# Second phase of an attention and expert kernel: norm of group 0 ahead of the next softmax, three value units summed by TensorE, scores with the position innermost, no residual additions

## What was changed

The scores are stored with the position innermost (p, t, h, s), and softmax views follow. GpSimd no longer adds the output bias to the residual: the bias comes with the row that is added when the projections are evicted, and VectorE adds the residual from `att` itself. On GpSimd the values of group 0 come ahead of its two score jobs. A third unit of group 0 (TURNED_SUMS) has its eight products summed by TensorE. VectorE makes the norm of group 0 ahead of the softmax of group 1. For groups 1 and 2 ScalarE normalises all four units. The places of BETWEEN and LATE_EXP move, and fewer dummy matmuls stand ahead of the first experts. For the last group the norm, the scaling and the final addition are two fused instructions for each unit, and the output is sent in two halves.

```diff
@@ -301,7 +300,7 @@
 
         def sc4(j):
 
-            return sc[:, j * B * P:(j + 1) * B * P].rearrange("p (t s h) -> p t s h", s=B, h=H)
+            return sc[:, j * B * P:(j + 1) * B * P].rearrange("p (t h s) -> p t s h", s=B, h=H)
 
         def slot_of(ring, k):
             return ring[:, (k % 2) * B * P:(k % 2 + 1) * B * P]
@@ -323,23 +322,20 @@
 
         POOL_VALUES = [[3], [1, 3], [1, 3], [1, 3]]
 
-        TURNED_SUMS = {0: he, 1: zf}
+        TURNED_SUMS = {0: he, 1: zf, 2: hT}
+
+        NORMAL_ACT = [GT // 2, GT, GT, GT // 2]
 
         sums_until = {}
 
-        BETWEEN = {(0, 0): [("turn_values", 1)], (0, 1): [("project", 1)], (0, 4): [("turn_h", 1)],
-                   (0, 5): [("router", 1)], (0, 7): [("turn_onehot", 1)],
-                   (1, 0): [("turn_values", 2)], (1, 1): [("project", 2)], (1, 4): [("turn_h", 2)],
-                   (1, 5): [("router", 2)], (1, 7): [("turn_onehot", 2)],
-                   (2, 0): [("turn_values", 3)], (2, 1): [("project", 3)], (2, 4): [("turn_h", 3)],
-                   (2, 5): [("router", 3)], (2, 7): [("turn_onehot", 3)]}
-
-        LATE_EXP = {(0, 1): 2, (0, 7): 3}
-
-        def ahead(g):
-
-            return g + 1 < GROUPS and ("turn_onehot", g + 1) not in BETWEEN.get((g, E - 1), [])
-
+        BETWEEN = {(0, 4): [("turn_values", 1)], (0, 5): [("project", 1)],
+                   (0, 7): [("turn_h", 1), ("router", 1), ("expert", 1), ("turn_onehot", 1)],
+                   (1, 2): [("turn_values", 2)], (1, 3): [("project", 2)], (1, 5): [("turn_h", 2)],
+                   (1, 6): [("router", 2), ("expert", 2)], (1, 7): [("turn_onehot", 2)],
+                   (2, 2): [("turn_values", 3)], (2, 3): [("project", 3)], (2, 5): [("turn_h", 3)],
+                   (2, 6): [("router", 3), ("expert", 3)], (2, 7): [("turn_onehot", 3)]}
+
+        LATE_EXP = {(0, 6): 2, (1, 1): 3}
 
         NORMAL_Z = {(3, 1): 0, (3, 4): 1, (3, 7): 2}
 
@@ -458,16 +454,19 @@
             for g in range(GROUPS):
 
                 j, b0 = g // 2, GT * (g % 2)
-                if g + 1 < GROUPS:
-                    sp.wait_ge(fin_done, g + 1)
-                else:
-
-                    sp.wait_ge(last_done, GT)
-                sp.dma_start(out[b0:b0 + GT, j * P:(j + 1) * P, :].rearrange("b p c -> p b c"),
-                             zf[:, (g % 2) * GC:(g % 2 + 1) * GC].rearrange("p (b c) -> p b c", c=P))\
-                    .then_inc(out_sent[g % 2], 16)
+                parts = 1 if g + 1 < GROUPS else 2
+                n = GT // parts
+                for k in range(parts):
+                    if g + 1 < GROUPS:
+                        sp.wait_ge(fin_done, g + 1)
+                    else:
+
+                        sp.wait_ge(last_done, n * (k + 1))
+                    at = (g % 2) * GC + k * n * P
+                    sp.dma_start(out[b0 + k * n:b0 + (k + 1) * n, j * P:(j + 1) * P, :].rearrange("b p c -> p b c"),
+                                 zf[:, at:at + n * P].rearrange("p (b c) -> p b c", c=P)).then_inc(out_sent[g % 2], 16)
             for i in range(2):
-                sp.wait_ge(out_sent[i], 16 * GROUPS // 2)
+                sp.wait_ge(out_sent[i], 16 * (GROUPS // 2 + i))
 
 
         @block.gpsimd
@@ -581,9 +580,7 @@
             def scores(i):
                 j, job = POOL_SCORES[i]
                 wait_for_qk(pool, j, job)
-                if i >= 2:
-
-                    pool.wait_ge(score_pool, i - 1)
+                pool.wait_ge(sum_pool, len(POOL_VALUES[0]))
                 slot = free_slot()
                 score_products(nc.gpsimd, slot, j, job, tree_pool)
                 halved[0] += 1
@@ -657,19 +644,14 @@
             scored = 0
             pool.wait_ge(w1_hi_done, 1)
             nc.gpsimd.tensor_tensor(w1_lo[:, :], w1_raw[:, :], w1_hi[:, :].bitcast(F32), ALU.subtract).then_inc(w1_lo_done, 1)
-            residual(0)
+            values(0)
             scores(0)
-            scored = 1
-            values(0)
-            residual(1)
             scores(1)
             scored = 2
             values(1)
+            scale_h(0)
             values(2)
-            scale_h(0)
-            residual(2)
             values(3)
-            residual(3)
             scale_h(1)
             scale_h(2)
             pool.wait_ge(x2n_done, B)
@@ -815,7 +797,7 @@
             def normal_h(g):
 
                 act.wait_ge(dev1_done, 2 * g + 2)
-                for t in range(GT // 2):
+                for t in range(NORMAL_ACT[g]):
                     k, c = g * GT + t, slice(g * GC + t * P, g * GC + t * P + P)
                     nc.scalar.activation(hn[:, c], hn[:, c], ACT.Identity, bias=off1[:, k:k + 1],
                                          scale=dev1[:, k:k + 1]).then_inc(normal1_done, 1)
@@ -855,9 +837,9 @@
 
             softmax_exp(0)
             values_copy(0)
-            softmax_exp(1)
             normal_h(0)
             h_copy(0)
+            softmax_exp(1)
             onehot_copy(0)
             for g in range(GROUPS):
                 for e in range(E):
@@ -1182,8 +1163,7 @@
 
             def softmax(g):
 
-                natural = sc4(g // 2)[:, GT * (g % 2):GT * (g % 2) + GT]
-                by_head = natural.rearrange("p t s h -> p t h s")
+                by_head = sc4(g // 2)[:, GT * (g % 2):GT * (g % 2) + GT].rearrange("p t s h -> p t h s")
                 n = GT * H
                 mx = smx[:, g * n:(g + 1) * n].rearrange("p (t h) -> p t h", h=H)
                 sm = ssm[:, g * n:(g + 1) * n].rearrange("p (t h) -> p t h", h=H)
@@ -1193,15 +1173,15 @@
                 if pool_scores_before(g):
                     dve.wait_ge(score_pool, pool_scores_before(g))
                 st(vec.tensor_reduce(mx, by_head, AX.X, ALU.max))
-                st(vec.tensor_tensor(natural, natural, mx.unsqueeze(2).broadcast_to((P, GT, B, H)), ALU.subtract))
-                return natural, by_head, mx, sm
-
-            def softmax_norm(g, natural, by_head, mx, sm):
+                st(vec.tensor_tensor(by_head, by_head, mx.unsqueeze(3).broadcast_to((P, GT, H, B)), ALU.subtract))
+                return by_head, mx, sm
+
+            def softmax_norm(g, by_head, mx, sm):
                 st = stepper(norm_step, 2 * g)
                 dve.wait_ge(fexp_done, g + 1)
                 st(vec.tensor_reduce(sm, by_head, AX.X, ALU.add))
                 st(vec.reciprocal(mx, sm))
-                vec.tensor_tensor(natural, natural, mx.unsqueeze(2).broadcast_to((P, GT, B, H)),
+                vec.tensor_tensor(by_head, by_head, mx.unsqueeze(3).broadcast_to((P, GT, H, B)),
                                   ALU.mult).then_inc(p_done, 1)
 
             def values(g):
@@ -1244,6 +1223,11 @@
                 base += 2 * GT
                 dve.wait_ge(stat_step, base)
                 mean, var = (aggr.rearrange("p (t k) -> p t k", k=2)[:, :, k] for k in range(2))
+                return base, mean, var
+
+            def row_norm(src, dev, off, done, before, normal, tiles):
+
+                base, mean, var = moments(src)
                 r = rsqrt_half(stepper(stat_step, base), var, LN_EPS)
                 vec.tensor_copy(dev, r).then_inc(done, 1)
                 dve.wait_ge(done, before + 1)
@@ -1252,21 +1236,25 @@
                 norm_steps[0] = base + 2 + 3 * NEWTON
 
                 dve.wait_ge(done, before + 2)
-                for t in range(GT // 2, GT):
+                for t in tiles:
                     vec.tensor_scalar(src[:, t * P:(t + 1) * P], src[:, t * P:(t + 1) * P], dev[:, t:t + 1],
                                       off[:, t:t + 1], ALU.mult, ALU.add).then_inc(normal, 1)
 
             def attention_out(g):
                 h = hn[:, g * GC:(g + 1) * GC]
                 dve.wait_ge(proj_ready, g + 1)
-                dve.wait_ge(resid_done, g + 1)
+                j, b0 = g // 2, GT * (g % 2)
+                dve.wait_ge(ld_att[j], 16)
+                if g % 2:
+                    dve.wait_ge(qkv_done, JT * LAST + j + 1)
                 if g >= 1:
 
                     dve.wait_ge(dev1_done, 2 * g)
-                vec.tensor_tensor(h, pg[1][:, :], resid[:, g * GC:(g + 1) * GC], ALU.add).then_inc(y_done, 1)
+                vec.tensor_tensor(h.rearrange("p (b c) -> p b c", c=P), pg[1][:, :].rearrange("p (b c) -> p b c", c=P),
+                                  att3(j)[:, b0:b0 + GT, QKV:W], ALU.add).then_inc(y_done, 1)
                 dve.wait_ge(y_done, g + 1)
                 k = slice(g * GT, (g + 1) * GT)
-                row_norm(h, dev1[:, k], off1[:, k], dev1_done, 2 * g, normal1_dve)
+                row_norm(h, dev1[:, k], off1[:, k], dev1_done, 2 * g, normal1_dve, range(NORMAL_ACT[g], GT))
 
             def h_low_part(g):
                 dve.wait_ge(hT_hi_done, g + 1)
@@ -1327,22 +1315,30 @@
                 if g >= 1:
                     dve.wait_ge(dev2_done, 2 * g)
                 k = slice(g * GT, (g + 1) * GT)
```

(70 more changed lines are left out.)

## The program it belongs to

```python
def _L0_ffn_ref(x, ...):                     # x: (256, 8, 128), or with the batch first
    qkv = x @ in_proj_w.T + in_proj_b
    q, k, v = jnp.split(qkv, 3, axis=-1)     # 16 heads of 8
    scores = jnp.einsum('tbhd,sbhd->bhts', q, k) * scale
    attn = jax.nn.softmax(scores, axis=-1)
    ctx = jnp.einsum('bhts,sbhd->tbhd', attn, v).reshape(T, B, C)
    attn_out = ctx @ out_w.T + out_b
    h = _layernorm(x + attn_out, ln1_g, ln1_b)
    flat = h.reshape(-1, C)
    logits = flat @ router_w.T + router_b
    probs = jax.nn.softmax(logits, axis=-1)
    _, top_i = jax.lax.top_k(probs, 2)
    assign = jnp.max(top_i, axis=-1)
    for e in range(E):                       # E = 8
        he = jax.nn.gelu(flat @ w1[e].T + b1[e], approximate=False)
        oe = he @ w2[e].T + b2[e]
        out = jnp.where((assign == e)[:, None], oe, out)
    return _layernorm(h + moe_out, ln2_g, ln2_b)
```

## Where the time went without the edit

| | before |
|---|---|
| time, median of 3 (lowest to highest) | 617.26 us (616.61 to 618.84) |
| the profiled execution | 617.76 us, span 616.0 us |
| PE, DVE, ACT, POOL busy in the whole span | 559.2, 502.1, 284.4, 271.9 us |
| 500 to 515 us: PE, DVE, ACT, POOL busy | 13.20, 13.64, 2.96, 8.07 us; PE clock 0.77 |
| 515 to 530 us | 14.91, 13.55, 10.67, 9.94 us; clock 1.00 |
| 545 to 560 us | 14.71, 11.00, 6.63, 12.56 us; clock 1.00 |
| 560 to 575 us | 13.58, 9.85, 3.92, 10.16 us; clock 0.77 |
| 575 to 590 us | 14.43, 10.81, 7.29, 2.55 us; clock 1.00 |

### One profiled run, no edit

The page is one execution under the profiler, slowest core; times in us unless marked ns, Lnnn a source line. Parts: engine busy times, 40 slices in busy tenths (PEclk is TensorE's granted clock), DMA queues, the critical chain, the costliest instruction groups (busy, mean ns, idle before and its releaser), DMA issues.

```text
span 616.0 us, 10957 instructions
## 1 busy us (share of the span) xinstructions
PE 559.2 (91%) x3862; PEld 496.0 (81%) x3862; DVE 502.1 (82%) x923; ACT 284.4 (46%) x526; POOL 271.9 (44%) x237
## 2 busy tenths in 40 slices
PE   6886999999999999999999999989877779998993
PEld 5786988989998998999899889979654657666762
DVE  5999888797888878878887888888574998887475
ACT  6673536535553644465365445536312024543441
POOL 3555123031514324271543438172674657849222
PEclk9998999999999999999999999999797997998998
DMA  8830000100100110111012011102470000000001
GB/s 279 290 127 0 2 0 19 43 1 15 40 22 0 34 61 0 32 45 34 0 51 77 0 43 42 51 0 60 149 313 1 0 1 1 1 1 1 1 18 52
DMA packets 17575, 29.33 MB, mean 48 GB/s; under 512 B 1664, under 2 KB 12168, under 8 KB 17552
## 3 DMA queue, kind: packets, MB, share of 16 engines
q1 hardware_dynamic: 17552, 29.04, 13.7%
HBM read 23.40 MB, written 5.64 MB: 47 GB/s over the span
## 4 chain that ended last, share of the span: by engine, by line
PE 50%; DVE 31%; issue 11%; POOL 5%; ACT 1%; DMA 1%; SPq 0%; DVEq 0%; ACTq 0%; POOLq 0%
DVE h_lo L944 5%; DVE state L986 4%; PE pu L295 4%; PE pu L297 4%; PE pu L296 4%; PE pg L295 4%; POOL state L491 4%; PE acc L295 3%; PE pg L297 3%; PE pg L296 3%; PE acc L296 3%; PE acc L297 3%; DVE hidden L959 3%; DVE kv L994 2%; DVE atn L1110 2%
## 5 line engine op out<-in xcount | busy, mean ns | idle before, releaser
L959 DVE SCALAR_TENSOR_TENSOR hidden<-hidden,coef,pu 128x512 f32<-128x512 f32 x144 | 106.0, 739 | 46.1 <-PE pu L297 29.3
L771 ACT ACTIVATE hidden<-pg 128x512 f32<-128x512 f32 x144 | 85.2, 597 | 112.9 <-PE pg L297 102.0
L944 DVE TENSOR_TENSOR h_lo<-hidden,h_hi 128x512 fp32r<-128x512 f32 x144 | 133.3, 927 | 1.5 <-DVE lnT L1005 0.2
L491 POOL TENSOR_TENSOR state<-state,qT 128x512 f32<-128x512 f32 x31 | 43.2, 1395 | 140.0 <-DVE state L986 140.0
L707 ACT ACTIVATE h_hi<-hidden 128x512 fp32r<-128x512 f32 x130 | 81.5, 627 | 44.9 <-DVE hidden L959 44.9
L295 PE MATMUL acc<-h_hi,w_hi 128*128 128x256 f32 x288 | 84.6, 294 | 4.3 <-DVE h_lo L944 4.3
L297 PE MATMUL acc<-h_hi,w_lo 128*128 128x256 f32 x288 | 81.5, 283 | 0.0
L296 PE MATMUL acc<-h_lo,w_hi 128*128 128x256 f32 x288 | 81.5, 283 | 0.0
L295 PE MATMUL pg<-x_hi,w_hi 128*128 (+1 forms) x270 | 81.2, 301 | 0.0
L295 PE MATMUL pu<-x_hi,w_hi 128*128 (+1 forms) x270 | 78.2, 290 | 0.5 <-DVE hidden L959 0.5
L297 PE MATMUL pg<-x_hi,w_lo 128*128 (+1 forms) x270 | 76.8, 285 | 0.0
(11 more groups left out here) (229 smaller groups left out, 1279.4 us busy)
## 6 DMA issues: line engine op xcount, KB each, us to landing
w_raw<-experts SPq DMA_DIRECT2D x5, 768.0 KB, 5.8
qkvp_scratch<-stage SPq DMA_DIRECT2D x7, 512.0 KB, 2.6
att<-qkvp_scratch SPq DMA_DIRECT2D x2, 1792.0 KB, 11.7
w_raw_third<-experts SPq DMA_DIRECT2D x3, 768.0 KB, 6.8
kq<-qkvp_scratch SPq DMA_DIRECT2D x2, 768.0 KB, 5.0
kq<-qkvp_scratch SPq DMA_DIRECT2D x2, 640.0 KB, 4.3
x_sb<-xT SPq DMA_DIRECT2D x9, 128.0 KB, 2.7
kq<-qkvp_scratch SPq DMA_DIRECT2D x2, 512.0 KB, 3.7
```

The source lines that it names most:

```text
L491: nc.gpsimd.tensor_tensor(s, s, qT[:, :].unsqueeze(1).broadcast_to((P, 2, T)), ALU.mult).then_inc(qs_done, 1)
L771: nc.scalar.activation(hidden[:, s:s + 2 * T], pg[n % 2][:, :], ACT.Silu).then_inc(silu_done, 1)
L944: vec.tensor_tensor(h_lo[:, s:s + 2 * T], hidden[:, s:s + 2 * T], h_hi[:, s:s + 2 * T].bitcast(F32), ALU.subtract).then_inc(lo_done, 1)
L959: vec.scalar_tensor_tensor(out=hidden[:, s:s + 2 * T], in0=hidden[:, s:s + 2 * T], scalar=coef[:, bass.ds(b * NE + n // 2, 1)], in1=pu[n % ...
```

## Expected

After 480 us it took VectorE, nearly always busy, and its order as the bound up to 568 us, later also its projection waits and TensorE's order. Gains of 2, 1 and 1 us: 617.3 - 4, about 613.5 us, range 608.5 to 619.5.

## Timing with the edit

The kernel now needs 1.6% more time.

The change made the kernel slower: 628.37 us as the median of 4 runs (626.67 to 631.16) against 616.93 us of the kernel before beside it (615.71 to 618.84), a ratio of 1.0157 with a 95% interval of 1.0118 to 1.0196 (the two medians divided give 1.0185, inside the interval). The profiled execution took 626.67 us with a span of 624.6 us, the fastest of the four, so the traces differ by 8.6 us where the medians differ by 11.4. Times and ratios are of fast runs, but the trace of the kernel with groups 2 and 3 one expert earlier is of a slow one, at 628.04 us against a median of 621.75.

The account below looks back on a forecast made before the run.

Parts of the forecast that it names:

- its rival: Projections behind later experts delay groups 1, 2 and 3 by about 2 us each: 6 against 3 gained, 620.5 us; slower 0.15.
- The head: Group 0 from values to mask: subtraction 1.1 us shorter, reductions 0.8, norm's wait about 2.8; experts start about 8 us earlier.
- Of the 8 us I keep 2: Group 0's experts start 8 us earlier, but group 1's projection, behind expert 5, stays near 524 us; 2 us kept.
- Add 1 from steadier pacing of groups 2 and 3: Groups 2 and 3: projections move back two experts, lighter VectorE work and an unstalled TensorE shorten the chain; 1 us gained.
- The end: Last group: the last norm no longer waits for ScalarE and the output leaves in two halves; 1 us gained.

## Looking back

### Why the prediction was wrong

It forecast 613.5 us and a faster kernel; 628.37 us was measured. Its sum took 4 us off: 2 kept of a lead of 8 us in group 0, 1 from groups 2 and 3, 1 at the end. The first two came out as losses, and the clock was no term of it. (617.3 - 4 is 613.3, and its rival sets 3 us gained against 6 where its own sum has 4; neither changes the outcome.)

**The main cause.** TensorE runs in written order, and the change put the values and projections of the next groups behind more experts: group 1's projection behind expert 5 instead of 1, those of groups 2 and 3 behind expert 3 instead of 1. The norm and the routing of a group can't begin ahead of its projection. The last value sum of groups 2 and 3 on VectorE and its turn on TensorE, before:

```profile
542.60 1.89 DVE L1110 TENSOR_REDUCE atn<-ring_dve 128x128 f32<-128x1024 f32 x1
...
544.54 0.66 PE pg L1589 x4
...
566.82 1.92 DVE L1110 TENSOR_REDUCE atn<-ring_dve 128x128 f32<-128x1024 f32 x1
...
568.80 1.12 PE pg L1589 x4
```

and after:

```profile
544.66 1.92 DVE L1091 TENSOR_REDUCE atn<-ring_dve 128x128 f32<-128x1024 f32 x1
...
552.62 0.60 PE L1584 MATMUL pg<-ident,atn 128*128 128x128 f32 x4
...
574.15 1.92 DVE L1091 TENSOR_REDUCE atn<-ring_dve 128x128 f32<-128x1024 f32 x1
...
579.76 0.60 PE L1584 MATMUL pg<-ident,atn 128*128 128x128 f32 x4
```

Before, TensorE turned the sums at once; after, they lay for 6.0 and 3.7 us. VectorE waited 20.1 us for projections instead of 5.8. The new places of the next groups' work among the experts alone (with the exponentials of group 3 behind expert 1 of group 1), put into the kernel before, took it from 619.28 to 637.83 us, a ratio of 1.0285, more than the whole change. The old places put back into the changed kernel took it from 1.0157 to 1.0084, and together with the old order of VectorE at the head (the softmax of group 1 ahead of the norm of group 0, its normalisation ahead of the routing of group 0) to 1.0021 (0.9989 to 1.0053).

**The head, right but a little too large.** The prediction said that the first softmax subtraction would fall to 0.69 us (it did), that the reductions on contiguous scores would be faster by an estimated 0.8 us for group 0 (they fell from 1.04 to 0.68 us each, 0.7 for the pair), that the residual of group 0 would come earlier, and that its experts would start about 8 us earlier. The mask was turned at 507.6 us instead of 515.0, 6.5 us earlier counted from the last eviction of the projected batch. The same subtraction took 2.50 us beside GpSimd's products (at 516.2 us) and 0.69 us with GpSimd idle (at 480.8 us). The Trainium skill, "GPSIMD Engine Reference", section 1, "Specifications", says that GpSimd shares its SBUF interfaces with VectorE, with contention for instructions with two SBUF inputs; these rows agree. Beside a shorter addition on GpSimd (128x128, at 501.9 us) VectorE's subtraction stayed at 0.69 us, and GpSimd's addition took 0.91 us instead of 0.46.

**"Of the 8 us I keep 2", missed by 5 us.** The prediction let most of the lead go into the later place of group 1's projection, which it put near 524 us, as before, and kept 2 us. The projection came at 525.1 us against 522.7 before, and counted from the last eviction the residual was 2.9 us late: nothing was kept. Two things did this. The new order that advances group 0 normalises the weights of group 1 behind the routing of group 0. The normalisation ended at 509.05 us against 508.35 before, and GpSimd's sums of group 1 at 521.2 us against 520.0, or 2.1 us later from the last eviction. And TensorE's turn of these sums, behind expert 4, began another 1.4 us later. With the old places put back TensorE stood idle for 7.1 us until the sums came, and with the old order at the head as well they were ready at 517.6 us and 4 us came back.

**"Add 1 from steadier pacing of groups 2 and 3", the step that failed most.** The prediction had seen that these projections move back by two experts, and took it that lighter work on VectorE would cover this. In place of a gain of 1 us, the stretch from the one-hot of group 1 to the residual of group 2 grew from 10.5 to 16.3 us and the same stretch for group 3 from 12.9 to 14.7 us; between each residual and the next one-hot only 0.7 and 1.0 us came back. With the old places put back the two stretches took 12.0 and 12.9 us. Lighter work couldn't cover it: the new places fix the distance from one mask to the next projection in experts of 2.1 us each at full clock, however early the sums are. Nor was VectorE the engine to relieve: it was taken as nearly always busy up to 568 us, and was busy for 11.0 of the 15 us from 545 us on. Placing the four steps of groups 2 and 3 one expert earlier each brought 0.98%, 6 us, back. The rival that the prediction named was this very mechanism, at about 2 us for each of groups 1, 2 and 3; the residuals came 2.9, then another 5.7, then another 1.9 us later.

**The clock, missing from the sum.** Where TensorE waits for a mask with its experts done, its clock falls: 0.50 from 531.5 to 543.5 us, the 1.2 GHz level. The chain there ran the bias matmuls of group 1 in 1.94 us and expert 0 in 1.98 us, against 1.09 us for the experts behind it:

```profile
542.55 1.94 PE r L1667 x8
...
546.61 1.98 PE r L1656 x8
...
549.59 1.09 PE r L1656 x8
```

The last group took 1.5 us longer from one-hot to sum for it: with dummy matmuls put into the changed kernel's waits and the clock at 1.00 it took the 19.1 us of the kernel before. In the same comparison 2.5 and 1.5 us of the two stretches above are the clock's. The Trainium skill, "TensorE: Matmul & The Clock Gate", section "HAM oscillation — how this bites in real kernels", describes matmuls that start throttled again after each wait for data; the trace agrees. But with the clock so held the kernel still took 1.0133 times the time before (1.0070 to 1.0196), which can't be told from the change's 1.0157. The clock is a follow-up cost of the waits and not the whole cause; its share in the median stays open.

**The end, right.** The forecast of 1 us from the fused last norm and the two output halves: from the last sum to the end of the span it was 9.85 us before and 8.7 after.

**What stays open.** The rest of the change (residual and bias folded, one sum more on TensorE, ScalarE normalising all units of two groups, the end) saves busy time and 1.1 us at the end, yet with the places and the head's order put back the time was level with before. The trace of that kernel, one of its fastest executions, has VectorE waiting 10.0 us for projections instead of 5.8, which takes up what was saved, but the parts were not run one by one. The late exponentials moved together with the places, too; only the kernel with groups 2 and 3 one expert earlier, which gained 6 us, left them where the change has them.

### What to carry to other kernels

When an engine runs in written order, ask of each moved piece when its inputs are ready and what stands ahead of it: work placed late is late however early its inputs come, and a lead in one group is worth something only if the next group's inputs lead as well. Read the wait ahead of the first consumer (here 5.8 us against 20.1) and not the busy time, which fell on VectorE while the kernel slowed down. Places and order have to be moved together: with the old places the old order at the head gave 4 us, with the new places it made the mask of group 0, and all behind it, 3 us later in the trace.

### What was not expected of the hardware

With the old places in the changed kernel, a stand of 7.1 us in TensorE's work was followed by 6.7 us at a granted clock of 0.53 although TensorE was then busy for 6.68 us of them, and the projection behind it took 1.84 us instead of 1.06. So here the wait on TensorE cost once as idle time and a second time in the work behind it, on the path that the wait had already made late. And two kernels with the same program up to there had granted clocks of 0.97 and 0.50 from 514 to 519 us, with TensorE busy throughout in both, and the next group's residual 2.3 us apart: a single trace shows a clock, not the clock of a kernel.
